# Softmax maxima added by the score matmul itself, in place of a ones-by-diagonal matmul

## The chip, the cores and the metric

The kernel runs on the eight cores of one Trainium2 chip. Each core takes 8 of the 64 batches and runs the same program; no core waits for another. The metric is the device time of the slowest core in microseconds (us). Before the change the median of three runs is 218.31 us (217.62 to 218.8).

## The reference, cut to what matters

A decoder layer: self-attention with rotary embedding, a linear position bias and a causal mask, then cross-attention, then a mixture of experts, each behind a layer norm.

```python
q, k, v = x @ wq.T, x @ wk.T, x @ wv.T          # then rotary on q and k, 16 heads of 8
scores = jnp.einsum('bhqd,bhkd->bhqk', q, k) / math.sqrt(Dh)
scores = scores + _alibi_slopes(H)[None, :, None, None] * rel[None, None]
scores = jnp.where(causal[None, None], jnp.float32(-1000000000.0), scores)
attn = jax.nn.softmax(scores, axis=-1)          # 128 x 128 for each head of each batch
out = jnp.einsum('bhqk,bhkd->bhqd', attn, v)
...
x = x + _L0_attn_ref(_layernorm(x, axis=-1), ...)
x = x + _L0_xattn_ref(_layernorm(x, axis=-1), ctx_1024, ctx_1024, ...)
x = x + _L0_ffn_ref(_layernorm(x, axis=-1), ...)   # 16 experts, 4 picked, and 2 shared
```

The change touches only the softmax of the self-attention: how the row maximum is taken away from the scores ahead of the exponential.

## The kernel before, in words

A core's 8 batches are two chunks of 4 batches. Queries and keys of a chunk lie stacked in `stacks` (`Qs`, `Ks`): 64 rows of causal mask and 56 rows of bf16 parts of q and k with rows for the position bias, 120 rows in all (`ROWS`). So one bf16 matmul of 120 rows yields finished scores. Two of the rows of each stack are spare: the k side holds ones there, the q side zeros.

A unit is four heads of one batch; there are 32 units (0 to 31), four for each batch. Each goes through three steps, and a table written out by `schedule()` (L78) and read by every engine as `ORDER` gives the order of all steps:

- S: TensorE (PE) makes the scores with queries on the partitions (L803); VectorE (DVE) takes the row maximum of each head (`mx`, L640); GpSimd (POOL) multiplies a negated identity by these maxima into a diagonal (`Dm`, L432).
- T: PE makes the same scores transposed, keys on the partitions. It first adds the negated maxima by a matmul of ones by `Dm` (L814), then the scores on top (L817). ScalarE (ACT) takes the exponential into `PT` (L495), of which there are two buffers.
- V: PE multiplies by the values into the bank `pV` (L828). After a batch's fourth unit ACT copies `pV` to `Uc` (L501), and the next batch's first V waits for that.

One round of the table holds the S of unit n, the T of unit n-2 and the V of unit n-3 (`T_LAG, V_LAG = 2, 3`). After a batch's fourth V its chain follows in steps spread over later rounds: C1 and C2 (transpositions), C3 (output projection, then norm statistics and, on POOL, the power that gives the deviation), N2, C4, C5, P2, C6, C7 (cross-attention), N3. Several batches' chains and the units go on side by side. When the first chunk's four batches are done, L3 and R route them, and the 18 experts of a chunk begin (E, F), one in each round; the second chunk's experts follow, so that 36 experts run to the end of the program.

Ahead of the rounds stands the entry: norm, projections, rotary, splitting of q and k into three bf16 parts, and 12 DMAs that stack each chunk (L355, on SyncE's queue, SP). The entry of the second chunk lies between the first rounds, as do the splitting of the expert weights into two parts (W: ACT copies, DVE subtracts, L625) and the masks of the cross-attention (MK, L630 to L633). `OTHER` says which units use a second pair of banks, which the experts take over at the first E.

Of the kernel before, what the change touches and what calls it, by code (L numbers as in the profile page):

```python
# [29 lines left out]
HEADS, HD = 16, 8  # L30
# [32 lines left out]
T_LAG, V_LAG = 2, 3  # L63
# [14 lines left out]
def schedule():  # L78
# [78 lines left out]
class Signals:  # L157


    def __init__(self, nc, ctx):  # L160
# [21 lines left out]
        self.s_ps, self.mx_ok, self.d_ok, self.t_ps = sem("s_ps"), sem("mx_ok"), sem("d_ok"), sem("t_ps")  # L182
# [24 lines left out]
LATE_COLS = ("wo", "wx", "nident", "rw", "kpos", "qpos", "before_g")  # L207
# [16 lines left out]
def decoder(nc, x, ctxT, lens, q_side, k_side, late, rows, gate, up, down, mask_rows, bias_rows, out):  # L224
# [4 lines left out]
    with ctx:  # L229
# [117 lines left out]
        def _(sp):  # L347
# [19 lines left out]
            for c in range(CHUNKS):  # L367
                for p, (q_ok, k_ok) in enumerate(((s.q0_ok, s.k0_ok), (s.q1_ok, s.k1_ok), (s.q2_ok, s.k2_ok))):
                    sp.wait_ge(q_ok, c + 1)
                    stack(c, 0, p)  # L370
                    sp.wait_ge(k_ok, c + 1)
                    stack(c, 1, p)
                if c == 0:
                    bias(1)
                    sp.dma_start(len_i[:, :], lens.unsqueeze(0).broadcast_to([128, BATCH])).then_inc(s.c_in, 16)
                    sp.dma_start(ctxs[:, :, :], ctxT.rearrange("b d k -> d b k")).then_inc(s.c_in, 16)
                    sp.dma_start(up_raw[:, :, :], up).then_inc(s.up_in, 16)
                    sp.dma_start(w_d[:, :, :], down).then_inc(s.down_in, 16)
# [361 lines left out]
        def _(pe):  # L740
# [9 lines left out]
            for step, i in ORDER:  # L750
# [40 lines left out]
                if step == "S":  # L791
# [12 lines left out]
                    last.then_inc(s.s_ps, 1)  # L804
                if step == "T":
                    pe.wait_ge(s.d_ok, i + 1)
# [188 lines left out]
```

## Time and profile before

| what | us |
|---|---|
| median of three runs | 218.31 |
| the profiled execution, whole | 217.88 |
| its span on the slowest core (core 7) | 216.1 |
| spans of the eight cores | 213.0 to 216.1 |
| busy in the span: PE, DVE, POOL, ACT | 173.8, 154.7, 125.6, 110.4 |

The span runs from the first to the last instruction of the slowest core; 1.8 us of the profiled execution lie outside it. The busy shares are means over unlike stages. Up to 30 us is the entry of the first chunk; from there to about 58 us the second chunk's entry, the weight splitting and the first units share the engines; from about 65 to 100 us units and chains run in an even beat; from 100 us on the experts come in, and from 168 us there is nothing but experts.

### The profile page before, as it was taken

How to read it: one execution, taken by the hardware profiler on the slowest of the kernel's cores; microseconds unless marked ns; L12 is line 12 of the kernel's file. 1: busy time of each engine (PE TensorE's matmuls, PEld its weight loads, DVE VectorE, ACT ScalarE, POOL GpSimd, SP SyncE). 2: the span in 40 equal slices, each digit the busy share in tenths (PEclk: the TensorE clock that was granted, in tenths of full speed). 3: DMA queues.
4: the chain of work that ended last, by engine and by line, in shares of the span. 5: the costliest groups of instructions: out<-in, count | busy, mean ns of one | idle time of the engine just before them, and what ended most of it. 6: DMA issues, size and time to landing. Idle time of an engine off the chain costs nothing.

```text
span 216.1 us, 3692 instructions; the slowest of 8 cores (213.0 to 216.1 us)
## 1 busy us (share of the span) xinstructions
PE 173.8 (80%) x1247; PEld 131.4 (61%) x1247; DVE 154.7 (72%) x370; ACT 110.4 (51%) x280; POOL 125.6 (58%) x119
## 2 busy tenths in 40 slices
PE   8386008568697999999959998999974999999980
PEld 6243004355264666667648777888854889888870
DVE  2349702969859999997999987986899556656650
ACT  2821500157245565556625575677740566776752
POOL 0585799985555878875532654546442256556462
PEclk9859655966559999999988999999996799999998
DMA  4960579755000000000000000000000100000001
GB/s 130 211 225 26 150 175 260 255 147 139 15 0 3 3 3 0 3 2 3 0 0 0 3 0 6 0 0 0 3 0 0 49 0 3 2 2 0 3 2 49
DMA packets 7699, 10.09 MB, mean 47 GB/s; under 512 B 1584, under 2 KB 6896, under 8 KB 7280
## 3 DMA queue, kind: packets, MB, share of 16 engines
q1 hardware_dynamic: 7680, 9.86, 16.4%
q8 instruction: 10, 0.16, 0.3%
q14 instruction: 9, 0.07, 0.1%
HBM read 6.19 MB, written 0.52 MB: 31 GB/s over the span
## 4 chain that ended last, share of the span: by engine, by line
PE 39%; DVE 24%; POOL 15%; issue 10%; ACT 7%; DMA 2%; POOLq 1%; SPq 0%; DVEq 0%
POOL stacks L344 7%; PE pV L904 6%; PE pY L904 5%; DVE th L731 3%; DVE mx L640 3%; POOL Dm L432 3%; ACT stacks L461 3%; PE pX L742 2%; DVE xn1T L737 2%; DMA mask_sb<-mask_rows_dram 2%; PE pV L828 2%; POOL xl L423 2%; DVE sd L661 2%; PE pH L891 2%; PE pU L891 1%
## 5 line engine op out<-in xcount | busy, mean ns | idle before, releaser
L432 POOL TENSOR_TENSOR Dm<-late_sb,mx 128x512 fp32r<-128x512 f32 x32 | 34.5, 1083 | 22.6 <-DVE mx L640 20.4
L452 POOL TENSOR_TENSOR xw<-kr,xw 128x512 f32<-128x512 f32 x18 | 23.0, 1277 | 27.8 <-ACT kr L547 27.8
L452 POOL TENSOR_TENSOR xw<-qr,xw 128x512 f32<-128x512 f32 x18 | 22.9, 1274 | 19.5 <-ACT qr L547 14.4
L547 ACT ACTIVATE kr<-pV,comb 128x128 f32<-128x128 f32 x64 | 18.2, 368 | 16.6 <-PE pV L904 16.5
L344 POOL COPY stacks<-mask_sb 64x2048 bf16<-64x2048 bf16 x11 | 21.5, 1994 | 5.2 <-DMA mask_sb<-mask_rows_dram 5.2
L904 PEld LDWEIGHTS pY<-w_d,xn1T 128*128 128x128 f32 x160 | 20.5, 191 | 2.5 <-DVE xn1T L737 1.2
L904 PE MATMUL pV<-w_d,xn1T 128*128 128x128 f32 x128 | 18.1, 287 | 4.7 <-DVE xn1T L737 4.7
L904 PE MATMUL pY<-w_d,xn1T 128*128 128x128 f32 x160 | 21.2, 275 | 0.7 <-DVE xn1T L737 0.7
L904 PEld LDWEIGHTS pV<-w_d,xn1T 128*128 128x128 f32 x128 | 17.2, 199 | 6.5 <-DVE xn1T L737 5.5
L495 ACT ACTIVATE PT<-pT 128x512 f32<-128x512 f32 x18 | 10.7, 596 | 20.4 <-PE pT L817 20.3
L547 ACT ACTIVATE qr<-pY,comb 128x128 f32<-128x128 f32 x56 | 16.0, 368 | 10.0 <-PE pY L904 10.0
L731 DVE SCALAR_TENSOR_TENSOR th<-th,pH 128x512 f32<-128x512 f32 x20 | 13.6, 682 | 8.8 <-ACT th L535 8.7
L731 DVE SCALAR_TENSOR_TENSOR th<-th,pS 128x512 f32<-128x512 f32 x16 | 11.0, 686 | 11.0 <-ACT th L535 10.9
L803 PE MATMUL pS<-stacks 120*128 120x128 bf16 x72 | 7.7, 235 | 13.7 <-DMA stacks<-split 12.0
L640 DVE TENSOR_REDUCE mx<-pS 128x4 f32<-128x512 f32 x18 | 12.3, 685 | 6.6 <-PE pS L803 6.4
L393 POOL TENSOR_TENSOR rstd<-veps,mhalf 128x1 f32<-128x1 f32 (+1 forms) x18 | 11.2, 623 | 8.1 <-DVE veps L570 8.0
L828 PE MATMUL pV<-PT,Vs 128*9 128x128 f32 x256 | 14.1, 295 | 1.9 <-ACT PT L495 1.8
L457 ACT ACTIVATE split<-qr 128x512 bf16<-128x512 f32 x4 | 2.5, 627 | 24.5 <-DVE qr L611 22.4
L803 PEld LDWEIGHTS pS<-stacks 120*128 120x128 bf16 x72 | 5.2, 104 | 16.1 <-DMA stacks<-split 12.2
L737 DVE SCALAR_TENSOR_TENSOR xn1T<-th,pU 128x512 f32<-128x512 f32 x20 | 13.7, 687 | 0.7
L535 ACT ACTIVATE th<-pH 128x512 f32<-128x512 f32 x20 | 12.2, 608 | 2.5 <-PE pH L893 2.2
L814 PE MATMUL pT<-Dm,ones_r 128*128 128x512 f32 x18 | 9.8, 547 | 3.1 <-POOL Dm L432 3.1
(172 smaller groups left out, 456.9 us busy)
## 6 DMA issues: line engine op xcount, KB each, us to landing
stacks<-split SPq DMA_DIRECT2D x24, 128.0 KB
gate_raw<-gate_dram SPq DMA_DIRECT2D x1, 1152.0 KB, 10.8
up_raw<-up_dram SPq DMA_DIRECT2D x1, 1152.0 KB, 12.2
w_d<-down_dram SPq DMA_DIRECT2D x1, 1152.0 KB, 14.1
xl<-x_dram SPq DMA_DIRECT2D x2, 256.0 KB, 5.3
stacks<-bias_rows_dram SPq DMA_DIRECT2D x2, 256.0 KB
out_dram<-xw SPq DMA_DIRECT2D x2, 256.0 KB, 2.3
ctxs<-ctxT_dram SPq DMA_DIRECT2D x1, 480.0 KB, 9.1
```

Source lines behind the costliest of these rows:

```text
L344: engine_copy(dst, src).then_inc(s.filled[c], 1)
L393: return pool.tensor_tensor(dst, var, mhalf[:, 0:var.shape[1]], ALU.pow)
L432: pool.tensor_tensor(Dm[:, i % 2], nidf.unsqueeze(1).broadcast_to([128, HU, SEQ]), mx[:, i % 2, :].unsqueeze(2).broadcast_to([128, HU, SEQ ...
L452: pool.tensor_tensor(so_far, yw[i % 2], so_far, ALU.add).then_inc(s.acc_ok, 1)
L535: act.activation(th[:, i % 2, :], H_BANK[SECOND[i]][:, :], ACT.Tanh, scale=0.5).then_inc(s.th_ok, 1)
L547: last = act.activation(yw[i % 2][:, q, :], bank[:, q * SEQ:(q + 1) * SEQ], ACT.Copy, scale=comb[:, m, q, e:e + 1])
L640: dve.reduce_max(mx[:, i % 2, :], S_BANK[OTHER[i]][:, :].rearrange("p (j k) -> p j k", j=HU), AX.X).then_inc(s.mx_ok, 1)
L731: dve.scalar_tensor_tensor(act_a[:, i % 2, :], th[:, i % 2, :], 1.0, H_BANK[SECOND[i]][:, :], ALU.add, ALU.mult).then_inc(s.a_ok, 1)
L737: dve.scalar_tensor_tensor(gb[:, i % 2, :], act_a[:, i % 2, :], 0.5, U_BANK[SECOND[i]][:, :], ALU.mult, ALU.mult).then_inc(s.g_ok, 1)
L803: last = pe.matmul(bank[:, j * SEQ:(j + 1) * SEQ], Qs[b // NB][0:ROWS, h, seq], Ks[b // NB][0:ROWS, h, seq], start=True, stop=True)
L828: last = pe.matmul(pV[j * TILE:j * TILE + VC, u * SEQ:(u + 1) * SEQ], Vs[:, b // NB, b % NB, u * HU + j, :], PT[:, i % 2, j * SEQ:(j + 1) ...
L904: last = pe.matmul(Y_BANK[SECOND[i]][:, q * SEQ:(q + 1) * SEQ], gb[:, i % 2, q * SEQ:(q + 1) * SEQ], w_d[:, e, :], start=True, stop=True)
```

## The change: what it does

The maxima no longer come in by a matmul of their own. A batch's 16 heads get one step M, after its four S. PE transposes `mx` (128 queries by 16 heads) into the corner `mxT` of the bank `pV`; ACT copies that, negated and rounded to bf16, into `nm` (the high part); DVE subtracts the high part from the negated maxima (the low part); SP moves each part by a DMA into one spare row of the batch's stacked q. Since the k side holds ones in these rows, the T matmuls themselves now add the negated maxima. T therefore comes after S by six rounds and V by eight, `PT` has three buffers, `Dm` on POOL and the matmul by ones go away, and the negated identity leaves the constants.

M of batch i waits for the 16 maxima of its batch, and from the third batch on for `uc_ok`, the copy of `pV` of the batch i-2; the first V of batch b waits until the low part of batch b+1 is made, since both use `pV`; the first T of a batch waits for its two DMAs.

```diff
-T_LAG, V_LAG = 2, 3
+T_LAG, V_LAG = 6, 8
+PROBS = 3
...
+        if n % UB == 0 and 0 < n <= UNITS:
+            order.append(("M", n // UB - 1))
...
-        mx = sb("mx", [128, 2, HU])
-        Dm = sb("Dm", [128, 2, HU, SEQ], F32R)
-        PT = sb("PT", [128, 2, W])
+        mx = sb("mx", [128, 2, HEADS])
+        nm = sb("nm", [HEADS, 2, 2, SEQ], BF16)
+        PT = sb("PT", [128, PROBS, W])
...
+        mxT = pV[0:HEADS, 0:SEQ]
...
+                if step == "M":
+                    c, g = i // NB, i % 2
+                    seq = slice(i % NB * SEQ, (i % NB + 1) * SEQ)
+                    for part, ready in enumerate((s.nm_hi, s.nm_lo)):
+                        row = MASK_ROWS + (HD - 2 + part) * ROW_GROUPS + BIAS_GROUP
+                        sp.wait_ge(ready, i + 1)
+                        sp.dma_start(Qs[c][row:row + 1, :, seq], nm[:, g, part, :]).then_inc(s.nm_in[g], 16)
...
-                    pool.tensor_tensor(Dm[:, i % 2], nidf.unsqueeze(1).broadcast_to([128, HU, SEQ]),
-                                       mx[:, i % 2, :].unsqueeze(2).broadcast_to([128, HU, SEQ]), ALU.mult).then_inc(s.d_ok, 1)
...
+                if step == "M":
+                    act.wait_ge(s.mt_ps, i + 1)
+                    if i >= 2:
+                        act.wait_ge(s.nm_in[g], 32 * (i // 2))
+                    act.activation(nm[:, g, 0, :], mxT, ACT.Copy, scale=-1.0).then_inc(s.nm_hi, 1)
...
+                if step == "M":
+                    dve.wait_ge(s.nm_hi, i + 1)
+                    dve.scalar_tensor_tensor(nm[:, g, 1, :], mxT, -1.0, nm[:, g, 0, :], ALU.mult, ALU.subtract).then_inc(s.nm_lo, 1)
...
+                if step == "M":
+                    pe.wait_ge(s.mx_ok, (i + 1) * UB)
+                    if i == 0:
+                        pe.wait_ge(s.v_ok, CHUNKS)
+                    else:
+                        pe.wait_ge(s.nm_lo, i)
+                    if i >= 2:
+                        pe.wait_ge(s.uc_ok, i - 1)
+                    transpose(mxT, mx[:, i % 2, :]).then_inc(s.mt_ps, 1)
                 if step == "T":
-                    pe.wait_ge(s.d_ok, i + 1)
+                    if u == 0:
+                        pe.wait_ge(s.nm_in[b % 2], 32 * (b // 2 + 1))
...
-                    pe.matmul(heads, ones_r[:, :], Dm[:, i % 2], start=True, stop=False)
                     for j in range(HU):
                         h = u * HU + j
-                        last = pe.matmul(bank[:, j * SEQ:(j + 1) * SEQ], Ks[b // NB][0:ROWS, h, seq], Qs[b // NB][0:ROWS, h, seq], start=False, stop=j == HU - 1)
+                        last = pe.matmul(bank[:, j * SEQ:(j + 1) * SEQ], Ks[b // NB][0:ROWS, h, seq], Qs[b // NB][0:ROWS, h, seq], start=True, stop=True)
...
                 if step == "V":
                     pe.wait_ge(s.p_ok, i + 1)
+                    if u == 0:
+                        pe.wait_ge(s.nm_lo, min(b + 2, BATCH))
```

On PE, in the kernel before, a batch's first V stands behind one S and one T of later units (here S of unit 11, T of 9, V of 8, then C4 of batch 0, C1 of batch 1, and S of 12).

```order
L803 MATMUL pH<-stacks 128x128 x4
L814 MATMUL pU<-Dm,ones_r 128x512
L817 MATMUL pU<-stacks 128x128 x4
L828 MATMUL pV<-PT,Vs 9x128 x4
L742 MATMUL pX<-q_sb,xn 128x128
L742 MATMUL pX<-q_sb,Uc 128x128 x4
L803 MATMUL pS<-stacks 128x128 x4
```

In the changed kernel the same place on PE, around the first V of batch 2, reads so; L819, L844 and L858 are now S, T and V, and L758 is the helper that transposes.

```order
L819 MATMUL pS<-stacks 128x128 x4
L844 MATMUL pT<-stacks 128x128 x4
L758 MATMUL pV<-q_sb,mx 16x128
L858 MATMUL pV<-PT,Vs 9x128 x4
L758 MATMUL pX<-q_sb,xn 128x128
L758 MATMUL pX<-q_sb,Uc 128x128 x4
L819 MATMUL pH<-stacks 128x128 x4
```

The matmul by `Dm` is gone, and the transposition of the next batch's maxima into `pV` stands right ahead of the V.

On DVE, in the kernel before, the same round holds one maximum between the norms of two batches and C1 (`rsum`, `at`).

```order
L574 TENSOR_SCALAR xn<-x,mv,rstd 128x128
L640 TENSOR_REDUCE mx<-pH 128x4
L574 TENSOR_SCALAR x<-xw,mv,rstd 128x128
L645 RECIPROCAL rsum<-pX 128x16
L646 TENSOR_TENSOR at<-pX,rsum 128x128
L640 TENSOR_REDUCE mx<-pS 128x4
```

In the changed kernel DVE makes the low part (L656) at that place.

```order
L585 TENSOR_SCALAR xn<-x,mv,rstd 128x128
L652 TENSOR_REDUCE mx<-pS 128x4
L656 SCALAR_TENSOR_TENSOR nm<-pV,nm 16x128
L585 TENSOR_SCALAR x<-xw,mv,rstd 128x128
L661 RECIPROCAL rsum<-pX 128x16
L662 TENSOR_TENSOR at<-pX,rsum 128x128
L652 TENSOR_REDUCE mx<-pH 128x4
```

Its low part has moved in behind the maximum, ahead of N3 and C1.

At the start, DVE in the changed kernel comes to the first low part only behind the second chunk's splitting, the masks and the fifth maximum.

```order
L631 TENSOR_TENSOR split<-kr,split 128x512
L636 TENSOR_TENSOR gate_l<-gate_raw,gate_h 128x768
L652 TENSOR_REDUCE mx<-pH 128x4
L641 CAST len_f<-len_i 128x8
L642 TENSOR_TENSOR qmask<-late_sb,len_f 128x8
L644 TENSOR_SCALAR kmask<-late_sb,len_f 128x120 x8
L636 TENSOR_TENSOR gate_l<-gate_raw,gate_h 128x768
L652 TENSOR_REDUCE mx<-pS 128x4
L656 SCALAR_TENSOR_TENSOR nm<-pV,nm 16x128
```

The first T now depends on the last row of this list, through a DMA that SP issues behind the 12 that stack the second chunk.

## Rows read from the trace of the kernel before

**Rows 1.** The page's 40 slices of 5.4 us: granted PE clock in tenths.

```profile
PEclk9859655966559999999988999999996799999998
```

**Rows 2.** Busy us by stretch (PE, PEld, DVE, ACT, POOL), then PE clock.

```profile
72.00:79.00 7.00, 6.89 (x85) 4.70 (x84) 6.65 (x21) 4.03 (x10) 5.62 (x8) 1.00 0.02 5
100.00:125.00 25.00, 22.59 (x179) 17.19 (x178) 22.86 (x78) 13.05 (x36) 9.93 (x12) 0.93 0.00 1
112.00:113.00 1.00, 1.00 (x5) 0.84 (x5) 0.93 (x4) 0.00 (x0) 1.00 (x2) 0.51 0.00 0
```

**Rows 3.** The chain that ended last: start, us, what (two pieces a beat apart).

```profile
75.13 0.36 DVE xw L668
...
82.11 0.36 DVE xw L668
```

**Rows 4.** Timeline of DVE, second chunk's entry: start, us, instruction [idle before].

```profile
22.14 0.69 DVE L614 TENSOR_TENSOR kr<-kr,split 128x512 f32<-128x512 f32 x1 [0.70 <-ACT split L457]
...
44.13 1.57 DVE L614 TENSOR_TENSOR kr<-kr,split 128x512 f32<-128x512 f32 x1
...
47.93 1.45 DVE L620 TENSOR_TENSOR split<-kr,split 128x512 bf16<-128x512 f32 x1 [1.63 <-ACT split L457]
...
52.04 1.02 DVE L631 TENSOR_TENSOR qmask<-late_sb,len_f 128x8 f32<-128x8 f32 x1
...
55.63 0.68 DVE L640 TENSOR_REDUCE mx<-pS 128x4 f32<-128x512 f32 x1
```

**Rows 5.** Timeline of POOL beside it.

```profile
45.11 1.60 POOL L412 TENSOR_TENSOR qr<-qr,split 128x512 f32<-128x512 f32 x1
...
52.00 1.04 POOL L432 TENSOR_TENSOR Dm<-late_sb,mx 128x512 fp32r<-128x512 f32 x1 [1.50 <-DVE mx L640]
```

**Rows 6.** DMA issues: KB each, median us from issue to landing.

```profile
out_dram<-xw SPq DMA_DIRECT2D x2, 256.0 KB, 2.3
...
len_i<-lens_dram SPq DMA_DIRECT2D x1, 4.0 KB, 6.4
```

**Rows 7.** Timeline of PE at the low clock: a T, then a V.

```profile
63.16 0.65 PE L817 MATMUL pT<-stacks 120*128 120x128 bf16 x4
63.74 0.62 PE L828 MATMUL pV<-PT,Vs 128*9 128x128 f32 x8
```

**Rows 8.** Timeline of PE at the full clock: C4 of batch 0, then units 7 to 11.

```profile
69.64 0.33 PE L742 MATMUL pX<-q_sb,xn 128*128 128x128 f32 x1 [1.12 <-DVE xn L574]
...
75.02 0.41 PE L828 MATMUL pV<-PT,Vs 128*9 128x128 f32 x8
75.36 0.40 PE L803 MATMUL pH<-stacks 120*128 120x128 bf16 x4
75.56 0.47 PE L814 MATMUL pU<-Dm,ones_r 128*128 128x512 f32 x1
75.88 0.40 PE L817 MATMUL pU<-stacks 120*128 120x128 bf16 x4
76.23 0.41 PE L828 MATMUL pV<-PT,Vs 128*9 128x128 f32 x8
76.62 0.33 PE L742 MATMUL pX<-q_sb,xn 128*128 128x128 f32 x1
```

**Rows 9.** Timeline of ACT in the same round: copy of pV, copy of C4.

```profile
75.49 0.60 ACT L457 ACTIVATE Uc<-pV 128x512 f32<-128x512 f32 x1
...
76.98 0.28 ACT L457 ACTIVATE xn2T<-pX 128x128 f32<-128x128 f32 x1
```

**Rows 10.** Timeline of DVE: C1's reciprocal, and C5's subtraction twice.

```profile
77.42 0.26 DVE L645 RECIPROCAL rsum<-pX 128x16 f32<-128x16 f32 x1
...
79.19 0.60 DVE L661 TENSOR_SCALAR sd<-sm,smax 128x120 f32<-128x120 f32 x1
...
100.50 0.28 DVE L661 TENSOR_SCALAR sd<-sm,smax 128x120 f32<-128x120 f32 x1
```

**Rows 11.** Timeline of PE: its longest stop among the first experts.

```profile
111.92 1.00 PE L742 MATMUL pX<-q_sb,Uc 128*128 128x128 f32 x4 [2.20 <-DVE xw L668]
```

More of the change, by code:

```diff
@@ L179, in __init__ @@
         self.v_ok, self.vw_ps, self.vw_ok = sem("v_ok"), sem("vw_ps"), sem("vw_ok")
-        self.s_ps, self.mx_ok, self.d_ok, self.t_ps = sem("s_ps"), sem("mx_ok"), sem("d_ok"), sem("t_ps")
+        self.s_ps, self.mx_ok, self.t_ps = sem("s_ps"), sem("mx_ok"), sem("t_ps")
+        self.mt_ps, self.nm_hi, self.nm_lo, self.nm_in = sem("mt_ps"), sem("nm_hi"), sem("nm_lo"), [sem(f"nm_in{g}") for g in range(2)]
         self.p_ok, self.pv_ps = sem("p_ok"), sem("pv_ps")
@@ L365, in _ @@
             sp.dma_start(gate_raw[:, :, :], gate).then_inc(s.gate_in, 16)
[L367 to L378, printed above, removed]
+            for step, i in ORDER:
+                if step == "A4":
+                    c = i
+                    for p, (q_ok, k_ok) in enumerate(((s.q0_ok, s.k0_ok), (s.q1_ok, s.k1_ok), (s.q2_ok, s.k2_ok))):
+                        sp.wait_ge(q_ok, c + 1)
+                        stack(c, 0, p)
+                        sp.wait_ge(k_ok, c + 1)
+                        stack(c, 1, p)
+                    if c == 0:
+                        bias(1)
+                        sp.dma_start(len_i[:, :], lens.unsqueeze(0).broadcast_to([128, BATCH])).then_inc(s.c_in, 16)
+                        sp.dma_start(ctxs[:, :, :], ctxT.rearrange("b d k -> d b k")).then_inc(s.c_in, 16)
+                        sp.dma_start(up_raw[:, :, :], up).then_inc(s.up_in, 16)
+                        sp.dma_start(w_d[:, :, :], down).then_inc(s.down_in, 16)
+                if step == "M":
[5 more added lines that the diff above has]
+                        sp.dma_start(Qs[c][row:row + 1, :, seq], nm[:, g, part, :]).then_inc(s.nm_in[g], 16)
             for m in range(CHUNKS):
@@ L489, in _ @@
                     copy(VWs[:, c], pX1[0:KEYS, :], s.vw_ok)
+                if step == "M":
[3 more added lines that the diff above has]
+                    act.activation(nm[:, g, 0, :], mxT, ACT.Copy, scale=-1.0).then_inc(s.nm_hi, 1)
                 if step == "T":
                     act.wait_ge(s.t_ps, i + 1)
-                    if i >= 2:
-                        act.wait_ge(s.pv_ps, i - 1)
-                    act.activation(PT[:, i % 2, :], T_BANK[OTHER[i]][:, :], ACT.Exp).then_inc(s.p_ok, 1)
+                    if i >= PROBS:
+                        act.wait_ge(s.pv_ps, i - PROBS + 1)
+                    act.activation(PT[:, i % PROBS, :], T_BANK[OTHER[i]][:, :], ACT.Exp).then_inc(s.p_ok, 1)
                 if step == "V" and i % UB == UB - 1:
@@ L635, in _ @@
                 if step == "S":
+                    b, u = divmod(i, UB)
                     dve.wait_ge(s.s_ps, i + 1)
-                    if i >= 2:
-                        dve.wait_ge(s.d_ok, i - 1)
-                    dve.reduce_max(mx[:, i % 2, :], S_BANK[OTHER[i]][:, :].rearrange("p (j k) -> p j k", j=HU), AX.X).then_inc(s.mx_ok, 1)
+                    if u == 0 and b >= 2:
+                        dve.wait_ge(s.mt_ps, b - 1)
+                    dve.reduce_max(mx[:, b % 2, u * HU:(u + 1) * HU], S_BANK[OTHER[i]][:, :].rearrange("p (j k) -> p j k", j=HU), AX.X).then_inc(s.mx_ok, 1)
+                if step == "M":
+                    dve.wait_ge(s.nm_hi, i + 1)
+                    dve.scalar_tensor_tensor(nm[:, g, 1, :], mxT, -1.0, nm[:, g, 0, :], ALU.mult, ALU.subtract).then_inc(s.nm_lo, 1)
                 if step == "C1":
@@ L828, in _ @@
                         last = pe.matmul(pV[j * TILE:j * TILE + VC, u * SEQ:(u + 1) * SEQ], Vs[:, b // NB, b % NB, u * HU + j, :],
-                                         PT[:, i % 2, j * SEQ:(j + 1) * SEQ], start=True, stop=True)
+                                         PT[:, i % PROBS, j * SEQ:(j + 1) * SEQ], start=True, stop=True)
                     last.then_inc(s.pv_ps, 1)
```

13 lines of the change are left out of this document (3 added, 10 removed).

## The prediction

> **What bounds the kernel now.** I read the clock line of the page first. From slice 12 (65 us) to the end the granted clock is near its full rate of 2.4 GHz; between 48 and 65 us it is mostly at 1.2 GHz [rows 1]. Then the busy times by stretch: from 72 to 79 us DVE is busy 6.65 of 7.00 us and PE 6.89, and from 100 to 125 us DVE 22.86 of 25 and PE 22.59 [rows 2]. Both look full, so the chain of waits has to say which one ends last. In it the residual add of C7 comes at 75.13 and again at 82.11, one beat of 6.98 us for a batch [rows 3], and between the two nearly every piece is DVE's (C7, N2, maximum, C1, maximum, C5) with PE steps that hand over between them. The beat is a ring of dependencies through DVE, ACT and PE; PE's 6.89 contains matmuls that no step of the ring waits for. POOL's `Dm` is not in this ring, so that POOL's multiplications go away is worth little there by itself.
>
> Three stretches have to be priced: the start up to C4 of batch 0 (at 69.64 in the kernel before [rows 8]), the beats from there to C4 of batch 4 (four beats on, 97.5 us), and the stretch in which the experts come in.
>
> **The start.** Before, T begins once POOL is through with its fills. After, the first T waits for SP's two DMAs of step M, and these for the low part on DVE, which stands behind the fifth maximum. That maximum ran from 55.63 to 56.31 [rows 4]. It comes earlier now: POOL no longer does `Dm` ahead of the second chunk's remainder (45.11 [rows 5], now from 41.9, when the queries' first part is copied), so ACT makes its second parts earlier and DVE's subtraction at 44.13, which took 1.57 beside POOL and 0.69 alone, is done at 44.8; the last split, at 47.93 behind 1.63 idle, can start at 45.75 (one of ACT's copies between), 2.2 sooner [rows 4]. The query mask took 1.02 and ended when a `Dm` of 52.00 to 53.04 did [rows 4, 5]; I put it at 0.2, which saves 0.8. The weight splitting behind gains some 0.25, as POOL's bias add ends earlier. Fifth maximum: 56.3 - 2.2 - 0.8 - 0.25 = 53.05. Low part: an operation of this width on DVE took 0.36 [rows 3], so 53.4. The DMA: 2.3 us from issue to landing for an output on an empty queue [rows 6]; against that a 4 KB load took 6.4 with the big weights queued ahead [rows 6]. SP's queue holds only the second chunk's stacks by then, so I take 2.3; the ends are 0.6 (no more than the issue itself) and 6.4. First T: 55.7.
>
> The Trainium skill, page "DMA: Bandwidth & Descriptors", puts about 2.0 us of fixed setup and completion on any DMA; with it the first T would come at 55.4 and the forecast below would fall by 0.3. No run here shows a DMA of this size alone.
>
> PE has nothing to do ahead of it but two S, so it begins at the low clock. There a T takes 0.58 and a V at most 0.62 [rows 7], an S 0.40, twice the 0.20 at the full rate [rows 7, 8]. Three T and two S end at 58.25; then M of batch 1 must make its trip PE, ACT (behind an exponential, 0.6 as the copy of the same size [rows 9]), DVE before the first V: 0.6 + 0.28 + 0.36 [rows 3, 9] and hand-overs, 1.5, so V at 59.8. Four V, three S, three T are 5.4 at the low clock and 2.7 at the full one; in the latter case the fourth T waits for the DMA of batch 1 (59.7 + 2.3 = 62.0) and the fourth V ends at 63.4, else at 65.2. I take 64.4.
>
> From there to C4 of batch 0 there are two M trips with the copy of `pV` ahead (below: V about 2.0 after the fourth V's end), 3.8 of PE work at the full clock (three rounds of S, T, V, C1, C2, C3), some 0.4 of waits and the last V of 0.34: 8.6. So C4 of batch 0 at 73.0 against 69.64: **+3.4**.
>
> **The beat.** Before, the fourth V of a batch starts at 75.02, `Uc` is copied from 75.49 to 76.09, and the next V starts at 76.23, 0.14 later [rows 8, 9]. After, what starts 0.14 behind `Uc` is M's transposition. ACT gets a transposition's result 0.36 after its start (C4 76.62, copy 76.98 [rows 8, 9]); the exponential beside it is through by then. So high part 76.6 to 76.88, low part on DVE 0.36, V at 77.4: 1.2 later. C4, C1 and DVE's reciprocal at 77.42 [rows 10] stand behind that V and move by 1.2. DVE has only the norm N3 to do meanwhile and then idles. Against this, C5's subtraction takes 0.60 beside a `Dm` and 0.28 without [rows 10], which gives back 0.32, and the one `Dm` matmul between C5's result and C7 on PE goes, 75.56 to 75.88 [rows 8], 0.32. Sum for a beat 1.2 - 0.64 = 0.56; four beats: **+2.2**. The other three `Dm` matmuls of a batch save PE time off the ring. T's DMA lands 2.3 after the low part, about when the round of that T comes up; up to 3 us it costs nothing.
>
> On contention the rows show the query mask and C5 held up by `Dm`. The Trainium skill, page "SBUF — State Buffer", in its section on contention, calls the port that VectorE and GpSimd share an exclusive lock. If every operation of DVE with two operands in SBUF were freed, N2 would gain another 0.1 in each beat: 0.4 less in all. The sum above does without it.
>
> **The experts come in.** S runs ahead by more rounds, so four maxima of 0.68 that before lay behind C4 of batch 4 are done by then: at most 2.7 off DVE, which is nearly full there [rows 2]. On the other side `OTHER` now gives unit 29 to the second banks, so the first E waits for the exponential of the T right ahead of it: 0.6 and hand-overs, up to 0.85. Part of the 2.7 falls where ACT's copies of L3 are waited for. Between -2.7 and -0.6 I take **-1.5**. Behind 125 us the order of experts and chains is the same and PE is the bound; the lateness stays.
>
> **Sum.** 217.9 for the profiled execution (216.1 span and 1.8 around it) + 3.4 + 2.2 - 1.5 = 222.0. The median of the runs shown is 0.4 above that execution; I leave it at 222.0.
>
> **Rivals.**
>
> The clock stays low. PE now stops 1.2 to 1.5 us in each beat. A stop of 1.12 did not lower the clock (69.64 [rows 8]; slices 12 and on [rows 1]); after one of 2.20 it stood at 0.51 [rows 2, 11]. The dense `Dm` matmuls no longer fill PE either. If it is low through the first batch, its 3.8 of PE work double, +3.8; with two of the four beats losing 1 us each on a stretch at half rate, another 2: 228. The page "TensorE: Matmul & The Clock Gate" of the Trainium skill (Part 1) speaks for this: it has the throttled rate as the default, and steady work as what releases it.
>
> PE was the bound after all, and the change is faster. If the 6.89 of 7.00 is what sets the beat, each beat loses four `Dm` of 0.32, gains one transposition of at most 0.33 (that of C4 [rows 8]), and the trip falls into time PE now has to spare: -0.95 a beat, -3.8 in four. With +3.4 and -1.5 that is 216.0. It decides if V does not wait on M's low part. Against it: the chain shows DVE between the PE pieces.
>
> The trip is hidden, but DVE still sets the beat: then only the 0.64 is won, -2.5 in four, and +3.4 - 2.5 - 1.5 gives 217.3, up to 219 with a DMA slower by 1.5. This is no change.
>
> **How the numbers follow.** The measurement can tell about 0.5% from nothing, 217.2 to 219.4. Chances: the forecast 0.54, low clock 0.18, faster 0.14, no change 0.14. The forecast's own range is 219.4 to 226: the start alone reaches from 63.4 to 65.2 and the DMA's 0.6 would take 1.7 off; a 6.4 landing would add 4 at the start and is the reason, with the clock, for the upper end. The whole range, 216.8 to 229, takes in the no-change case and most of the low-clock one. Slower 0.72, within 0.14, faster 0.14.
>
> **What would show it.** In the changed kernel's timeline: the first T at about 55.7, the first V 1.5 behind the third T, C4 of batch 0 near 73, a beat of 7.5 between two residual adds of C7, a stop of PE of over 1 us ahead of each batch's first V that DVE's low part ends, and DVE idle ahead of the reciprocal. A beat of 6.4 or less, or a first T before 54, would make it wrong; the clock line tells the low-clock rival at once.

## The result, and the profile after

The changed kernel took 229.97 us (median of 4 runs, 229.17 to 230.52) and the kernel before, on the same chip, 218.09 us (4 runs, 217.62 to 218.80): a ratio of 1.0539 [1.0491, 1.0587]. The forecast was 222.0 in 216.8 to 229.0. The direction came out as forecast, the size did not: 11.9 us instead of 4.1, about 1 us above the upper end. Ratios and intervals here compare only executions in the faster of two states (in the other, the cores of one die show a lower granted clock), so a ratio can differ a little from the quotient of two medians, and where the kernel before had no such execution none is given.

From the page of the changed kernel: the span, the granted clock in 40 slices, and the engines' and DMA's shares of the chain that ended last.

```profile
span 228.4 us, 3583 instructions; the slowest of 8 cores (223.8 to 228.4 us)
PEclk9769758755558999999999799999999599999996
PE 38%; DVE 24%; DMA 12%; ACT 8%; SPq 7%; issue 7%; POOL 1%; POOLq 1%; DVEq 0%; ACTq 0%
DMA stacks<-nm 8%; PE pV L934 6%; SPq L361 6%; PE pY L934 5%; DVE mx L652 3%; DVE th L747 3%; ACT stacks L466 2%; DMA stacks<-split 2%; PE pV L858 2%; DVE xn1T L753 2%; DMA mask_sb<-mask_rows_dram 2%; PE pU L788 2%; PE pH L921 2%; PE pX L758 2%; DVE xn L585 1%
```

The largest single item of the last chain is new: the DMAs `stacks<-nm`, 8% of 228.4 us. Against [rows 1] the low rate lasts some 6 us longer at the start, with a first T that comes later, and behind it the clock is about as high as before. So I looked for waits first.

I cut the span of the slowest core at three matmuls of PE: C4 of batch 0, C4 of batch 4, and the first expert matmul. C4 is line 758 and the first expert matmul line 921.

| stretch, us (slowest core) | before | after | more | forecast |
|---|---|---|---|---|
| start to C4 of batch 0 | 69.64 | 79.42 | +9.8 | +3.4 |
| four beats, to C4 of batch 4 | 27.86 | 30.60 | +2.7 | +2.2 |
| to the first expert matmul, and on to the end | 6.05 + 112.55 | 6.48 + 111.9 | -0.2 | -1.5 |

The sum is +12.3 of span, as the pages have it (216.1 and 228.4). The start holds 6.4 of the 8.2 us by which the forecast was short.

**The start.** Timeline of PE after: first T, first M transposition behind it, first V, a later T, C4 of batch 0. Columns are start, us, instruction and, in brackets, the idle time before it and what ended that.

```profile
61.07 0.61 PE L844 MATMUL pT<-stacks 120*128 120x128 bf16 x4 [8.18 <-DMA stacks<-nm]
...
63.18 0.42 PE L758 MATMUL pV<-q_sb,mx 128*16 128x128 f32 x1
64.97 0.61 PE L858 MATMUL pV<-PT,Vs 128*9 128x128 f32 x8 [1.37 <-DVE nm L656]
...
75.27 0.40 PE L844 MATMUL pT<-stacks 120*128 120x128 bf16 x4 [1.01 <-DMA stacks<-nm]
...
79.42 0.33 PE L758 MATMUL pX<-q_sb,xn 128*128 128x128 f32 x1
```

Timeline of DVE after: the query mask, and the low part for which the first T's DMA waits.

```profile
48.80 0.17 DVE L642 TENSOR_TENSOR qmask<-late_sb,len_f 128x8 f32<-128x8 f32 x1
...
52.14 0.27 DVE L656 SCALAR_TENSOR_TENSOR nm<-pV,nm 16x128 bf16<-16x128 f32 x1
```

The low part was ready at 52.41, a microsecond before the forecast (53.4). The first T then came 8.7 us later. Timeline of SP (the second row groups four DMAs, the first of them at 51.78), and the landing times, from issue, of the 16 DMAs of step M:

```profile
39.92 11.81 SPq L361 DMA_DIRECT2D stacks<-split  x12
51.78 13.57 SPq L393 DMA_DIRECT2D stacks<-nm  x4
```

```profile
DMA to landing us min/median/max: 1.6/1.6/8.4
```

Stretches after (busy us of PE, PEld, DVE, ACT and POOL, then the granted clock, the DMA engines' share and GB/s):

```profile
54.00:56.00 2.00, 0.00 (x0) 0.00 (x0) 0.47 (x1) 0.00 (x0) 0.00 (x0) 0.50 0.56 126
56.00:58.00 2.00, 0.00 (x0) 0.00 (x0) 0.00 (x0) 0.00 (x0) 0.00 (x0) 0.50 0.43 83
58.00:60.00 2.00, 0.00 (x0) 0.00 (x0) 0.00 (x0) 0.00 (x0) 0.00 (x0) 0.50 0.16 42
```

Every engine stands still from 56 to 60 us, and only the DMA engines work. SP's list was empty by then, as forecast; the DMA engines were not. The T starts at 61.07, when the DMA share has run down. M's two DMAs move 16 packets of 256 bytes each; the trace has 16 of these 32 between 53.2 and 54.0 us and the other 16, in close pairs, from 56.5 to 60.3. I read that as DMA engines that ran out of older work one after the other, so that the landing is set by the last of them; the packets don't name their engine, so this reading is not shown. In the kernel before, the DMA engines of its slowest core are idle from 56 us on:

```profile
56.00:58.00 2.00, 1.12 (x5) 0.63 (x5) 2.00 (x3) 0.00 (x0) 1.60 (x2) 0.50 0.00 0
```

**The beat.** Timeline of PE after, one batch on (M's transposition, first V, C4, the next batch's first T), and of DVE (residual of C7, C1's reciprocal, C5's subtraction, the next residual):

```profile
85.40 0.27 PE L758 MATMUL pV<-q_sb,mx 128*16 128x128 f32 x1 [0.26 <-ACT Uc L462]
86.74 0.41 PE L858 MATMUL pV<-PT,Vs 128*9 128x128 f32 x8 [1.07 <-DVE nm L656]
87.08 0.33 PE L758 MATMUL pX<-q_sb,xn 128*128 128x128 f32 x1
...
89.90 0.40 PE L844 MATMUL pT<-stacks 120*128 120x128 bf16 x4 [0.51 <-DMA stacks<-nm]
```

```profile
84.53 0.34 DVE L684 SCALAR_TENSOR_TENSOR xw<-pX,rsum,xw 128x128 f32<-128x128 f32 x1
...
87.88 0.26 DVE L661 RECIPROCAL rsum<-pX 128x16 f32<-128x16 f32 x1 [0.99 <-PE pX L758]
...
89.66 0.28 DVE L677 TENSOR_SCALAR sd<-sm,smax 128x120 f32<-128x120 f32 x1
...
92.35 0.34 DVE L684 SCALAR_TENSOR_TENSOR xw<-pX,rsum,xw 128x128 f32<-128x128 f32 x1
```

Where [rows 3] show 6.98 from residual to residual, it is now 92.35 - 84.53 = 7.82, and from C4 to C4 30.60 / 4 = 7.65 on average. PE stops for 1.07 ahead of the first V, as forecast, DVE for 0.99 ahead of the reciprocal [rows 10], and C5's subtraction takes 0.28 where [rows 10] had 0.60. The waits of the whole kernel after (us in total, times, longest) have both new stops:

```profile
PE pT L844 <- DMA stacks<-nm: 10.5, 4, 8.2
PE pV L858 <- DVE nm L656: 7.1, 7, 1.4
```

**The experts.** Timeline of PE after: C4 of batch 4, T of unit 28, first expert matmul.

```profile
110.02 0.33 PE L758 MATMUL pX<-q_sb,xn 128*128 128x128 f32 x1
...
113.10 0.40 PE L844 MATMUL pT<-stacks 120*128 120x128 bf16 x4 [0.80 <-DMA stacks<-nm]
...
116.50 0.47 PE L921 MATMUL pH<-x3h,gate_l 128*128 128x512 f32 x1 [1.17 <-ACT PT L506]
```

The price that the forecast named (the exponential of the T right ahead on the second banks) is there with 1.17 us, and T waits 0.80 for its DMA. Up to this matmul no gain shows against the two stops: it comes 6.48 us behind C4 of batch 4, and 6.05 in the kernel before, whose rows on its slowest core are these:

```profile
97.50 0.33 PE L742 MATMUL pX<-q_sb,xn 128*128 128x128 f32 x1
...
103.55 0.48 PE L891 MATMUL pH<-x3h,gate_l 128*128 128x512 f32 x1
```

### The profile page after: what moved, and what is told of

It is laid out like the page before. It is cut to its first block, busy times and chain, and to the rows that moved or that the text cites. A ratio compares the mean times of both kernels' runs of the same rounds, so it can differ in the third digit from the quotient of the medians.

```text
span 228.4 us, 3583 instructions; the slowest of 8 cores (223.8 to 228.4 us)
## 1 busy us (share of the span) xinstructions
PE 166.6 (73%) x1223; PEld 128.4 (56%) x1223; DVE 151.0 (66%) x378; ACT 111.8 (49%) x288; POOL 92.0 (40%) x87
## 4 chain that ended last, share of the span: by engine, by line
PE 38%; DVE 24%; DMA 12%; ACT 8%; SPq 7%; issue 7%; POOL 1%; POOLq 1%; DVEq 0%; ACTq 0%
DMA stacks<-nm 8%; PE pV L934 6%; SPq L361 6%; PE pY L934 5%; DVE mx L652 3%; DVE th L747 3%; ACT stacks L466 2%; DMA stacks<-split 2%; PE pV L858 2%; DVE xn1T L753 2%; DMA mask_sb<-mask_rows_dram 2%; PE pU L788 2%; PE pH L921 2%; PE pX L758 2%; DVE xn L585 1%
## 5 line engine op out<-in xcount | busy, mean ns | idle before, releaser
L558 ACT ACTIVATE kr<-pV,comb 128x128 f32<-128x128 f32 x64 | 18.3, 368 | 16.6 <-PE pV L934 16.5
L350 POOL COPY stacks<-mask_sb 64x2048 bf16<-64x2048 bf16 x11 | 22.0, 2035 | 5.5 <-DMA mask_sb<-mask_rows_dram 5.5
L934 PEld LDWEIGHTS pY<-w_d,xn1T 128*128 128x128 f32 x160 | 21.0, 196 | 2.7 <-DVE xn1T L753 1.2
L934 PEld LDWEIGHTS pV<-w_d,xn1T 128*128 128x128 f32 x128 | 17.3, 200 | 6.6 <-DVE xn1T L753 5.5
L747 DVE SCALAR_TENSOR_TENSOR th<-th,pH 128x512 f32<-128x512 f32 x20 | 13.7, 683 | 10.5 <-ACT th L546 10.5
L858 PE MATMUL pV<-PT,Vs 128*9 128x128 f32 x256 | 13.8, 291 | 7.1 <-DVE nm L656 7.1
L819 PE MATMUL pS<-stacks 120*128 120x128 bf16 x68 | 8.0, 251 | 14.5 <-DMA stacks<-split 11.8
L506 ACT ACTIVATE PT<-pT 128x512 f32<-128x512 f32 x17 | 10.1, 594 | 16.1 <-PE pT L844 15.8
L652 DVE TENSOR_REDUCE mx<-pH 128x4 f32<-128x512 f32 x15 | 10.3, 684 | 9.9 <-PE pH L819 9.8
L652 DVE TENSOR_REDUCE mx<-pS 128x4 f32<-128x512 f32 x17 | 11.6, 685 | 7.0 <-PE pS L819 6.9
L819 PEld LDWEIGHTS pS<-stacks 120*128 120x128 bf16 x68 | 5.6, 116 | 17.0 <-DMA stacks<-split 12.0
L844 PE MATMUL pT<-stacks 120*128 120x128 bf16 x68 | 7.3, 237 | 10.5 <-DMA stacks<-nm 10.5
L546 ACT ACTIVATE th<-pH 128x512 f32<-128x512 f32 x20 | 12.2, 608 | 4.0 <-PE pH L923 3.7
L506 ACT ACTIVATE PT<-pU 128x512 f32<-128x512 f32 x15 | 8.9, 597 | 10.3 <-PE pU L844 10.3
## 6 DMA issues: line engine op xcount, KB each, us to landing
up_raw<-up_dram SPq DMA_DIRECT2D x1, 1152.0 KB, 13.5
```

Of the source, the lines that this page charges most:

```text
L350: engine_copy(dst, src).then_inc(s.filled[c], 1)
L506: act.activation(PT[:, i % PROBS, :], T_BANK[OTHER[i]][:, :], ACT.Exp).then_inc(s.p_ok, 1)
L546: act.activation(th[:, i % 2, :], H_BANK[SECOND[i]][:, :], ACT.Tanh, scale=0.5).then_inc(s.th_ok, 1)
L558: last = act.activation(yw[i % 2][:, q, :], bank[:, q * SEQ:(q + 1) * SEQ], ACT.Copy, scale=comb[:, m, q, e:e + 1])
L652: dve.reduce_max(mx[:, b % 2, u * HU:(u + 1) * HU], S_BANK[OTHER[i]][:, :].rearrange("p (j k) -> p j k", j=HU), AX.X).then_inc(s.mx_ok, 1)
L747: dve.scalar_tensor_tensor(act_a[:, i % 2, :], th[:, i % 2, :], 1.0, H_BANK[SECOND[i]][:, :], ALU.add, ALU.mult).then_inc(s.a_ok, 1)
```

## The experiments

Ratios are against the kernel before on the same chip. On the chips of the later experiments the experts' stretch, whose code most of them leave alone, is 1 to 2 us longer and the kernel before takes 219.3 to 222.1 us; so ratios are compared, and stretches ahead of the experts.

**own_queue: the two DMAs of M from another queue.** In all 16 of them only the issuer changes:

```diff
-  SP:   sp.wait_ge(ready, i + 1);   sp.dma_start(Qs[c][row:row + 1, :, seq], nm[:, g, part, :])
+  POOL: pool.wait_ge(ready, i + 1); pool.dma_start(Qs[h][row:row + 1, :, seq], nm[:, g, part, :])
```

> The changed kernel, with step M's 16 DMAs issued from POOL's queue instead of SP's, where 12 DMAs that stack the second chunk stand ahead of the first two. Theory (the first T is late because its DMA lies behind the stacking DMAs in SP's queue, 8.2 us of waiting on the slowest core): the first T comes at about 56 instead of 57 to 61 us, and the time falls by 3 to 5 us, from 230 to about 226. Rival (the DMA engines themselves are full until about 59 us, whichever queue asks): first T stays at 59 or later and the time within 1 us of 230.

230.56 us, 1.0516 [1.0473, 1.0558]: no different from the changed kernel, and the fall to 226 that the theory expected did not come. The first T came between 54.8 and 59.3 us on the 8 cores (57.1 to 61.1 before this edit). PE's first T on two cores (6, then 0), and a stretch on core 0:

```profile
54.84 0.61 PE L844 MATMUL pT<-stacks 120*128 120x128 bf16 x4 [1.48 <-DMA stacks<-nm]
```

```profile
59.30 0.61 PE L844 MATMUL pT<-stacks 120*128 120x128 bf16 x4 [5.04 <-DMA stacks<-nm]
```

```profile
56.00:58.00 2.00, 0.00 (x0) 0.00 (x0) 0.00 (x0) 0.00 (x0) 0.00 (x0) 0.50 0.44 104
```

The order in SP's list explains some 2 us at most. On core 0 the low part's landing still takes 5.2 on a queue of its own while the engines move 104 GB/s of other data; over the 8 cores it reaches from 1.6 to 5.4. The Trainium skill, page "DMA: Bandwidth & Descriptors", section "Issuing engines are not separate DMA queues", says that DMAs of all issuers run on the same 16 engines and interleave there; the 5.04 us agree with it.

**late_down: the load of the down weights issued behind the first M.**

```diff
-                    sp.dma_start(w_d[:, :, :], down).then_inc(s.down_in, 16)   # among the loads ahead of the second chunk
+                    if i == 0:      # behind the two DMAs of step M
+                        sp.dma_start(w_d[:, :, :], down).then_inc(s.down_in, 16)
```

> The changed kernel, with the load of the down weights (1152 KB) issued behind the first M's two DMAs instead of ahead of the second chunk's stacking. Theory (the first M's DMAs wait for what stands ahead of them in the queue, and the weights hold up the stacking): the first T comes some 3 to 4 us sooner, about 56 us, and the time falls by 3, to 227. Rival (the stacking DMAs alone, at their own rate of some 130 GB/s, are the backlog): the first T moves by under 1 us and the time stays at 230.

227.75 us, 1.0369 [1.0331, 1.0407]. The first T came at 54.0 to 56.0 on all cores. On the slowest (core 2), PE's first T and C4 of batch 0, and a stretch:

```profile
54.74 0.61 PE L845 MATMUL pT<-stacks 120*128 120x128 bf16 x4 [1.90 <-DMA stacks<-nm]
...
73.30 0.33 PE L759 MATMUL pX<-q_sb,xn 128*128 128x128 f32 x1
```

```profile
52.00:54.00 2.00, 0.61 (x4) 0.34 (x4) 2.00 (x5) 0.00 (x0) 0.00 (x0) 0.50 0.20 47
```

With 1.1 MB less ahead of it the DMA share is 0.20 at 52 to 54 us, and the low part's DMA lands in 1.7 to 2.4 on the 8 cores. So the late landing comes from what the engines still have to move. It isn't all of the loss: 3.7% stay.

**own_bank: M's transposition into a bank that V does not use.**

```diff
-        mxT = pV[0:HEADS, 0:SEQ]
+        mxT = pY[0:HEADS, 0:SEQ]
-  M: if i >= 2: pe.wait_ge(s.uc_ok, i - 1)
-  V: if u == 0: pe.wait_ge(s.nm_lo, min(b + 2, BATCH))
+  M of batch 0: pe.wait_ge(s.rope_ok, 2 * CHUNKS) in place of s.v_ok
+  L3 of chunk 0: pe.wait_ge(s.nm_lo, BATCH)
```

> The changed kernel, with the transposed maxima in the bank pY, which nothing else uses in that stretch, instead of a corner of pV; so V no longer waits for M's low part, and M no longer for the copy of pV. Theory (the trip PE, ACT, DVE ahead of each batch's first V sets the beat): the stop of PE ahead of those V goes, the beat between two residual adds of C7 falls from 7.6 to 6.4 us, the first V comes 1.4 us sooner behind the third T, and the time falls by about 7, from 230 to 223. Rival (T's wait for its DMA takes the place of the stop): the beat stays over 7.2 and the time falls by less than 3.

224.96 us, 1.0199 [1.0125, 1.0272]. The wait of V for DVE's low part is gone, with it most of the beat's loss, and some of the start's (15.0 to 16.5 us from the first T to C4 of batch 0 on the 8 cores, where the changed kernel has 17.2 to 18.8). C4 on core 3, two batches apart by one beat:

```profile
87.33 0.33 PE L758 MATMUL pX<-q_sb,xn 128*128 128x128 f32 x1
93.92 0.33 PE L758 MATMUL pX<-q_sb,xn 128*128 128x128 f32 x1
```

6.59, which is 1.07 less than the changed kernel's 7.66 (79.42 to 87.08) and 0.39 less than the 6.98 of before. So the trip through `pV` costs 1.07, and what is won beside it is 0.39. The slowest core (5) shows what is late next: a T that waits for its DMA, and the clock after it.

```profile
85.90 0.40 PE L841 MATMUL pT<-stacks 120*128 120x128 bf16 x4 [1.53 <-DMA stacks<-nm]
```

```profile
86.00:88.00 2.00, 2.00 (x21) 1.24 (x21) 0.99 (x5) 0.88 (x2) 0.08 (x1) 0.56 0.00 0
```

That beat took 8.66 (C4 at 82.07 and 90.73). On core 3 a T stopped 1.60 us, at 70.94, and its clock stayed at 1.00.

**own_bank_queue: both together.**

```diff
+  own_bank and own_queue in one kernel
```

> Both: the maxima in pY and M's DMAs on POOL's queue. Theory (two separate causes that add up): 230 - 4 - 7 = 219, about the kernel before. Rival (one hides the other): no better than the better of the two alone, 223.

223.45 us, 1.0143 [1.0075, 1.0212]. The interval overlaps own_bank's; no separate gain of the queue is to be read from it, and the sum of both gains (219) that the theory expected did not come. First T 54.8 to 59.0, beats 26.3 to 27.7 for four.

**first_banks: the units from 28 on, whose T's the experts come in behind, on the first banks.**

```diff
-OTHER = [n % 2 if ORDER.index(("T", n)) < FIRST_E else 0 for n in range(UNITS)]
+OTHER = [n % 2 if ORDER.index(("T", n)) < FIRST_E and n < 28 else 0 for n in range(UNITS)]
```

> The changed kernel, with units 28 to 31 kept on the first pair of banks, as in the kernel before, so that the first E need not wait for the exponential of unit 29. Theory (that wait, 1.17 us on PE, is why the experts' entrance gave nothing back): the first E comes 5.3 us after C4 of batch 4 instead of 6.4, and the time falls by about 1 us, from 230 to 229. Rival (DVE sets the pace there anyway): the first E moves, the second and third do not, and the time falls by under 0.3 us.

229.99 us, 1.0444 [1.0384, 1.0504], on another chip than the changed kernel's 1.0539 [1.0491, 1.0587]; the two intervals meet, so the time alone doesn't separate them. The rows do. PE of the slowest core, C4 of batch 4 and the first expert matmul, now without a stop:

```profile
108.73 0.33 PE L758 MATMUL pX<-q_sb,xn 128*128 128x128 f32 x1
...
114.09 0.48 PE L921 MATMUL pH<-x3h,gate_l 128*128 128x512 f32 x1
```

5.36 us between them, on the other cores 4.6 to 5.3, where the changed kernel has 6.3 to 6.6. The third expert moves too: 12.9 to 13.7 us behind C4 of batch 4, after 14.6 to 15.0; so the rival, by which only the first would move, fell. And it is 0.7 to 1.5 less than the 6.05 of the kernel before: a gain at the experts' entrance was there, behind the stops.

**own_bank_lag: own_bank, and T and V one round later** (`T_LAG, V_LAG = 7, 9` in place of 6, 8), to give M's DMA one round more.

> The maxima in pY, with T seven and V nine rounds behind S instead of six and eight, so that the DMA of M has a round more to land. With the maxima in pY alone T waited 0.5 to 1.6 us for it in most batches, and the clock fell behind some of these stops. Theory (the DMA's landing is the next limit, and the falls follow from the stops): the stops go, no clock fall between 70 and 100 us on any core, C4 of batch 0 to C4 of batch 4 in 26 us on every core (26.4 to 28.5 with the lag of six), and the time comes to about 223 (ratio 1.01 to the kernel before, 1.02 with the lag of six). Rival (a round more at the start costs what it wins): ratio 1.02 again.

224.78 us, 1.0223 [1.0172, 1.0275]: no gain over own_bank. Four beats took 27.65 on every core, where own_bank's reached from 26.4 to 28.5; but 6.95 for a beat is not own_bank's 6.59. The trace of the next run, which has the same lags and the same beat, shows why.

**all_four: own_bank, late_down, first_banks and lags of 7 and 9.**

```diff
+  the edits of own_bank, late_down and first_banks
-T_LAG, V_LAG = 6, 8
+T_LAG, V_LAG = 7, 9
```

> Maxima in pY, lag 7 and 9, the down weights loaded behind the first M, units 28 to 31 on the first banks. Theory (four separate costs): 223 less 3 for the load and less 1 for the first E, 219, ratio 1.00 to the kernel before. Rival (the causes overlap): no better than the maxima in pY with the late load would give, ratio 1.01.

219.28 us, 0.9957 [0.9932, 0.9982]: the loss of 5% is gone with these edits together. DVE of core 1:

```profile
80.61 0.28 DVE L657 SCALAR_TENSOR_TENSOR nm<-pY,nm 16x128 bf16<-16x128 f32 x1 [0.19 <-ACT nm L501]
80.81 0.33 DVE L685 SCALAR_TENSOR_TENSOR xw<-pX,rsum,xw 128x128 f32<-128x128 f32 x1
```

With the lag of 7 the low part stands ahead of C7's residual in DVE's order, and waits there for ACT's high part. The residual and the norm behind it are late, and C4 stops for that norm:

```profile
82.19 0.33 PE L759 MATMUL pX<-q_sb,xn 128*128 128x128 f32 x1 [0.51 <-DVE xn L586]
```

**all_four_early: all_four, with MK and the third expert's weights (`W` 2) behind M of batch 0** in the table that sets the order:

```diff
-  3: (("VW", 0), ("MK", 0), ("W", 2)), 4: (("VW", 1),), 5: (("W", 3),),
+  3: (("VW", 0),), 4: (("VW", 1),), 5: (("MK", 0), ("W", 2)), 6: (("W", 3),),
```

> As the four together, with the masks of the cross-attention and the third part of the weight splitting moved behind the first M, so that DVE makes the first low part some 3 us sooner. Theory (the first T is then bound by that low part and its DMA): first T at 52 to 53 instead of 55, and 2 us less in the time, ratio 0.99. Rival (the first M's DMA still lies behind the second chunk's stacking in SP's queue, which issues until 51.7): first T at 54 or later and no gain over the four together.

218.88 us, 0.9932 [0.9898, 0.9966]. Against all_four's interval no difference can be told. The low part is ready at 49.6 to 51.4, some 3 us sooner, but the first T comes at 54.1 to 56.9 and not at the expected 52 to 53, so the rival held: T waits for the DMA; C4 of batch 0 comes at 68.1 to 70.9, in all_four at 68.3 to 71.2.

**lag_six and lag_ten: the same edits with the lags at 6, 8 and at 10, 12,** to put the low part behind the residual again.

```diff
-T_LAG, V_LAG = 7, 9
+T_LAG, V_LAG = 6, 8      # lag_six
+T_LAG, V_LAG = 10, 12    # lag_ten
```

> Maxima in pY, late load of the down weights, units 28 to 31 on the first banks, and the lag of six and eight as in the changed kernel: all four without the longer lag. Theory (with the lag of seven M's low part falls ahead of C7's residual on DVE and holds the beat at 6.95; with six it stands behind the beat's maximum and the beat is 6.6, but T stops for its DMA and the clock falls on some cores): C4 of batch 0 to C4 of batch 4 in 26.4 us on cores whose clock holds, 27 and more on others, ratio 0.995 to 1.00. Rival (the beat is DVE's own and does not hang on M's place): 27.6 on all cores as with seven, ratio 0.996.

> The same with T ten and V twelve rounds behind S, so that M stands where it stood with six and eight against the chain and its DMA has six rounds to land. Theory: no stop of T for a DMA behind the first one, no clock fall among the beats, 26.4 us or less from C4 of batch 0 to that of batch 4 on every core, ratio 0.985. Rival (the four further rounds ahead of the first T cost what the beats win): ratio 0.995 or more.

lag_six 219.48 us, 1.0001 [0.9974, 1.0028]; lag_ten 217.50 us, **0.9918 [0.9892, 0.9945]**, the lowest ratio of the study, though its interval meets those of all_four, all_four_early and lag_ten_early. It lies between the theory (0.985) and the rival (0.995 or more). The first line of its page, then PE of its slowest core (first T, C4 of batches 0 and 4, first expert matmul):

```profile
span 215.0 us, 3582 instructions; the slowest of 8 cores (213.0 to 215.0 us)
```

```profile
57.97 0.63 PE L842 MATMUL pT<-stacks 120*128 120x128 bf16 x4
...
72.16 0.33 PE L759 MATMUL pX<-q_sb,xn 128*128 128x128 f32 x1
...
97.30 0.33 PE L759 MATMUL pX<-q_sb,xn 128*128 128x128 f32 x1
...
101.86 0.47 PE L918 MATMUL pH<-x3h,gate_l 128*128 128x512 f32 x1
```

No stop stands in brackets at any of these: T comes so late in the order that neither the backlog nor a trip is waited for. Four beats take 25.15 on every core, 2.7 less than before, and C4 of batch 4 falls at 97.30, where before had 97.5. Three of these beats take 6.5 to 6.6 and the fourth 5.5: lag_ten's last S is done at 89.4 us (105.7 in the kernel before), so no maximum is left in that beat. The work moved ahead: C4 of batch 0 comes at 70.4 to 72.2, where before had 67.5 to 69.6. DVE shows no idle time ahead of the reciprocal any more, where it had 0.99 after the change:

```profile
79.10 0.27 DVE L657 SCALAR_TENSOR_TENSOR nm<-pY,nm 16x128 bf16<-16x128 f32 x1
...
79.55 0.24 DVE L662 RECIPROCAL rsum<-pX 128x16 f32<-128x16 f32 x1
```

In lag_six the beats differ from core to core (26.5 to 27.5 for four).

**lag_ten_early: lag_ten with the table of all_four_early.**

> Lag ten and twelve, with the cross-attention's masks and the third part of the weight splitting behind the first M. Theory: little is left to win at the start, since the first T waits for its DMA behind the stacking in either case: first T within 1 us of the kernel with lag ten, ratio 0.98 to 0.985. Rival (the low part is the bound): first T 2 to 3 us sooner, ratio 0.975.

218.10 us, 0.9949 [0.9925, 0.9972]: nothing won.

**before_late_down: the kernel before, with the down weights loaded one chunk later.** It asks whether the gain of lag_ten is only that of the load, which the kernel before could have had too.

```diff
+                if c == 1:
                     sp.dma_start(w_d[:, :, :], down).then_inc(s.down_in, 16)
```

> The kernel before, with only the load of the down weights moved behind the second chunk's stacking. It tells whether the gain of the best version comes from the change at all. Theory (before, the first T hangs on POOL's fills and the stacked second chunk is not needed until unit 16, so nothing waits for that load): first T at 42 to 44 us as before, ratio 1.00. Rival (the load held the kernel before up as well): C4 of batch 0 a microsecond or more sooner, ratio 0.99, and the best version owes its gain to the load.

221.88 us (10 runs, 221.01 to 223.60) beside 222.10 (11 runs, 221.02 to 226.55) for the kernel before on this chip; no interval came with it. The ranges lie on each other: by itself the later load is worth nothing that shows here. In the traces the first T comes at 42.9 to 44.8 and C4 of batch 0 at 68.2 to 69.3, no sooner than before. So lag_ten's gain is not that of the load alone. That it is the gain of the removed `Dm` work is not shown: the longer lag itself takes the maxima out of the last beat and away from the experts' entrance, and no run has the kernel before with a longer lag.

## Why the prediction was right or wrong

**The start: wrong, and the step that failed is the landing.** "SP's queue holds only the second chunk's stacks by then, so I take 2.3; the ends are 0.6 ... and 6.4." It measured 8.4 on the slowest core, above the upper end that I had set. The premise on SP's list held for the low part (the high part, ready at 49.44, stood behind that list until 51.78); what I left out is that all issuers share the DMA engines. The 2.3 MB of weights had landed by 48.5 us, but of the twelve stacks of 128 KB behind them a part was still moving, at a DMA share of 0.43 to 0.56 from 54 to 58 us. The 6.4 us of a 4 KB load behind the weights [rows 6] was the row that this place resembled; it stood in the sum only as an end, and the value taken was that of an empty queue. The metric adds to the miss: the slowest of 8 cores counts, and C4 of batch 0 now comes between 74.2 and 79.4 us, where before it came between 67.5 and 69.6. In late_down, with the load out of the way, the first T came at 54.74 for 55.7 forecast, so the landing was the one term ahead of it that failed. That C4 of batch 0 came at 73.30 there for 73.0 forecast is luck: from T to C4 it took 18.56, and 18.35 in the changed kernel, where the forecast has 17.3.

One thing stays open: in the changed kernel the weights themselves took longer to land (13.5 and 17.0 us for the up and down weights on its slowest core, before 12.2 and 14.1; over the cores 12.8 to 13.9 and 15.1 to 18.5, before 10.6 to 13.7 and 12.5 to 17.8) although they were issued within 0.7 us of the same times, and no run looked for the reason.

In sizes: first T 5.4 too late, the end of the fourth V another 0.4 later than taken (all four at the low clock, as one of my two ends had it), and a T's stop of 1.01 at 75.27 that I had no term for; in sum 6.4 with what came early.

**The beat: right in its mechanism.** Forecast 7.5, of which 1.2 the trip; measured 7.65 on average and 1.07 for the trip (own_bank). The 0.64 given back came to 0.39, so two misses partly cancel in the sum. The DMA's trip was put at 2.3 with "up to 3 us it costs nothing". From issue to landing, the pair of one batch (at 86.0 and 86.7) reads:

```profile
DMA to landing us min/median/max: 1.6/2.4/3.2
```

So the low part's takes 3.2 us, and T stops for the rest, 0.51 at 89.90. It isn't for standing behind the high part: the next pair, issued at 93.66 and 94.48, landed in 1.6 both times. The DMA queues from 86 to 90 us hold one packet of another kind, and from 93.5 to 97 us, with the pair's landing, none (packets, MB, share of the engines; KB, median us):

```profile
q8 instruction: 1, 0.02, 1.4%
```

```profile
q1 hardware_dynamic: 64, 0.01, 1.4%
stacks<-nm SPq DMA_DIRECT2D x2, 4.0 KB, 1.6
```

That packet is 16 KB of the program's own instructions, moved from 87.83 to 88.75. Of M's 32 packets 31 had moved by 88.0, and the last followed at 88.74. Behind batch 0 the 8 cores of the changed kernel have 56 such pairs: in 23 the low part took 2.9 to 3.6 us, and in exactly these a 16 KB packet of instructions was moving; in the other 33 it took 1.8 at most. The term that I had at nothing was the program's own loading, which takes its turn on the DMA engines. The Trainium skill's figure in "DMA: Bandwidth & Descriptors", section "Anatomy of one DMA — SWDGE (gpsimd) path", of about 2.0 us fixed for a DMA is above the 1.6 of an undisturbed one here, and the measurement decides.

**The experts: wrong.** -1.5 forecast, -0.2 measured to the end of the program. The step that failed is the price, not the gain: E waits 1.17 us for the exponential, which the forecast put at 0.85, and T waits 0.80 for its DMA, for which it had no term. In first_banks, without these stops, the first expert comes up to 1.5 us sooner behind C4 than in the kernel before. How much of that is the maxima's and how much the missing `Dm` matmuls', the runs don't separate. On the slowest cores the third expert already comes 1.7 us sooner behind C4 of batch 4 than before (14.8 against 16.5); what is lost again behind it stays open.

**The rivals.** "PE was the bound" fell: a beat of 7.65, not 6.0. "The trip is hidden" fell as long as `pV` holds it, and came nearly true in own_bank, where a beat took 6.59 for the 6.34 that this rival has (6.98 - 0.64). "The clock stays low" came true on cores 0, 1 and 5 of the changed kernel only, after a first V that had stopped 1.35 to 1.48 us: one beat of 8.8 to 9.0 there. It isn't what made the time: on the slowest core, 3, the clock was at 1.00 in every 2 us from 72 to 102 us.

**Contention.** The query mask took 0.17 (forecast 0.2) and C5's subtraction 0.28 (0.28 forecast). The Trainium skill, page "SBUF — State Buffer", section "Who interferes with whom", has VectorE and GpSimd exclude each other at the port that they share; both numbers agree with it.

## What to carry to other kernels

A DMA that sends a few KB from SBUF to SBUF in the middle of a kernel is priced by what the DMA engines still have to move when it is issued, not only by the queue that it stands in; read the DMA share of that stretch first, and move bulk loads that nobody needs soon behind it. When a small result replaces a large operation, look at which buffer it borrows and at what stands ahead of it on its engine: the borrowed bank cost 1.07 us a batch and the wrong place in DVE's order 0.4, and the removed work had given back 0.39. Where the slowest of many cores counts, a new wait costs its worst landing, not its median.

## What the runs showed of the hardware

- A 4 KB DMA from SBUF to SBUF landed in 1.6 us (median) with idle engines and in 8.4 behind a backlog whose DMA share ran from 0.58 at 52 us down to 0.16 at 58 to 60. A queue of its own left up to 5.4.
- Beside a 16 KB packet of the program's own instructions the low part's 4 KB took 2.9 to 3.6 us with the engines otherwise idle, and 1.6 to 1.8 without one (56 pairs on the 8 cores of the changed kernel).
- The length of a stop of PE doesn't alone tell whether the granted clock falls. It fell to the level of 1.2 GHz after stops of 1.35 to 1.48 (changed kernel, cores 5, 1 and 0), 1.53 and 1.63 (own_bank, core 5), and not after 1.48 (changed kernel, cores 2 and 4) nor after 1.60 to 1.95 (own_bank, cores 0, 3 and 4).
